# Expert outputs added block by block to the output, instead of kept as block rows and combined at the end

## The diff under test

`y_rows`, its zero fill, the copies to it and the combine at the end are gone. `xt` is stored to the output as soon as it is there. The rows in `xn_rows` are 16 elements longer and carry each row's weight for every expert. For each block GpSimd takes the column of the block's expert from the gathered rows (`share`), gathers the same rows of the output (`part_sum`), VectorE adds share times product, and GpSimd scatters the sums back. A second index table sends unused slots out of bounds, where the scatter drops them. In the loop the gather of the rows of block b + 2 stands behind the scatters of block b. The first `wo` load waits for `tokens_known` and the stored weights instead of `rows_known`.

```diff
-    xn_rows = nc.dram_tensor("xn_rows", [N, D], F32).ap()
-    y_rows = nc.dram_tensor("y_rows", [BMAX * SLOTS, D], F32).ap()
+    xn_rows = nc.dram_tensor("xn_rows", [N, D + X], F32).ap()
...
+        part_sum = at("part_sum", 51200, [P, 2, D])
+        new_sum = at("new_sum", 55296, [P, 2, D])
...
+        claim = sb("claim", [P, 3, 2, NIDX])
+        idx_all = sb("idx_all", [P, NIDX, 4], I32)
...
-            sp.wait_ge(zero_set, 1)
-            sp.dma_start(y_rows[(X - 1) * SLOTS:BMAX * SLOTS, :].rearrange("(p j) d -> p j d", p=SLOTS // 2),
-                         zero_row[0:SLOTS // 2, :].unsqueeze(1).broadcast_to([SLOTS // 2, 2 * (BMAX - X + 1), D])).then_inc(y_zeroed, 16)
...
-                sp.dma_start(xn_rows[t * P:t * P + n, :], xn2[0:n, t % 2, :]).then_inc(st_xn[t % 2], 16)
+                sp.dma_start(xn_rows[t * P:t * P + n, 0:D], xn2[0:n, t % 2, :]).then_inc(st_xn[t % 2], 16)
+                sp.dma_start(out[t * P:t * P + n, :], xt[0:n, t, :]).then_inc(st_x2, 16)
                 if t + 4 < NT:
                     reload(t + 4)
             sp.wait_ge(o_ps, NT)
             load(W1B, 0)
+            sp.wait_ge(gates_ready, 1)
+            gates = gate[:, 1, :].rearrange("p (t e) -> p t e", e=X)
+            sp.dma_start(xn_rows[0:(NT - 1) * P, D:D + X].rearrange("(t p) e -> p t e", p=P), gates[:, 0:NT - 1, :]).then_inc(st_gates, 16)
+            sp.dma_start(xn_rows[(NT - 1) * P:N, D:D + X], gates[0:LAST, NT - 1, :]).then_inc(st_gates, 16)
             sp.wait_ge(blocks_ready, 1)
             last_block = sp.value_load(block_expert[0:1, 32:33], min_val=X - 1, max_val=BMAX - 1)
-            sp.wait_ge(rows_known, 1)
+            sp.wait_ge(tokens_known, 1)
+            sp.wait_ge(st_gates, 32)
...
-            for t in range(NT):
-                sp.wait_ge(comb, t + 1)
-                n = P if t < NT - 1 else LAST
-                sp.dma_start(out[t * P:t * P + n, :], xt[0:n, t, :]).then_inc(st_out, 16)
-            sp.wait_ge(st_out, 16 * NT)
...
+            def rows_at(table, idx, a):
+                n = P if a == 0 else SB
+                return dict(in_=table, out_offset=None, in_offset=bass.IndirectOffsetOnAxis(ap=idx[0:n, a:a + 1], axis=0))
+
             def fetch(b):
                 pool.wait_ge(g_trans, b + 1)
-                g.tensor_copy(idx_now[:, 0:1], idx_all[:, 0, bass.ds(b, 1)]).then_inc(idx_ready, 1)
-                g.tensor_copy(idx_now[0:SB, 1:2], idx_all[0:SB, 1, bass.ds(b, 1)]).then_inc(idx_ready, 1)
-                pool.wait_ge(idx_ready, b * 2 + 2)
+                g.tensor_copy(idx_now[:, :], idx_all[:, bass.ds(b, 1), 0:2].rearrange("p o c -> p (o c)")).then_inc(idx_ready, 1)
+                pool.wait_ge(idx_ready, b + 1)
                 hold(0)
-                g.indirect_dma_start(out=grow[:, 0, :], out_offset=None, in_=xn_rows,
-                                     in_offset=bass.IndirectOffsetOnAxis(ap=idx_now[:, 0:1], axis=0)).then_inc(gath_a, 16)
-                g.indirect_dma_start(out=grow[0:SB, 1, :], out_offset=None, in_=xn_rows,
-                                     in_offset=bass.IndirectOffsetOnAxis(ap=idx_now[0:SB, 1:2], axis=0)).then_inc(gath_b, 16)
+                g.indirect_dma_start(out=grow[:, 0, :], **rows_at(xn_rows, idx_now, 0)).then_inc(gath_a, 16)
+                g.indirect_dma_start(out=grow[0:SB, 1, :], **rows_at(xn_rows, idx_now, 1)).then_inc(gath_b, 16)
+
+            def take_share(b):
+                own = pool.value_load(block_expert[0:1, bass.ds(b, 1)], min_val=0, max_val=X - 1)
+                pool.wait_ge(g_trans, b + 2)
+                g.tensor_copy(share[:, 0:1], grow[:, 0, bass.ds(own + D, 1)]).then_inc(share_ready, 1)
+                g.tensor_copy(share[0:SB, 1:2], grow[0:SB, 1, bass.ds(own + D, 1)]).then_inc(share_ready, 1)
+                pool.wait_ge(share_ready, b * 2 + 2)
+
+            def fetch_sums(b):
+                g.tensor_copy(idx_sum[:, :], idx_all[:, bass.ds(b, 1), :].rearrange("p o c -> p (o c)")).then_inc(sum_idx, 1)
+                pool.wait_ge(sum_idx, b + 1)
+                hold(1)
+                g.indirect_dma_start(out=part_sum[:, 0, :], **rows_at(out, idx_sum, 0)).then_inc(sum_got, 16)
+                g.indirect_dma_start(out=part_sum[0:SB, 1, :], **rows_at(out, idx_sum, 1)).then_inc(sum_got, 16)
+
+            def put_sums(b):
+                for a, n in ((0, P), (1, SB)):
+                    pool.wait_ge(yb_done, b * 2 + 3 + a)
+                    hold(2 + a)
+                    g.indirect_dma_start(out=out, out_offset=bass.IndirectOffsetOnAxis(ap=idx_sum[0:n, 2 + a:3 + a], axis=0),
+                                         in_=new_sum[0:n, a, :], in_offset=None, bounds_check=N - 1, oob_is_err=False).then_inc(sum_put, 16)
 
             pool.wait_ge(slots_ready, 1)
             pool.wait_ge(st_xn[0], 16 * (NT // 2))
             pool.wait_ge(st_xn[1], 16 * (NT // 2))
+            pool.wait_ge(st_gates, 32)
             fetch(0)
+            pool.wait_ge(st_x2, 16 * NT)
+            pool.wait_ge(slots_ready, 2)
+            fetch_sums(0)
             pool.wait_ge(blocks_ready, 1)
             last_block = pool.value_load(block_expert[0:1, 32:33], min_val=X - 1, max_val=BMAX - 1)
-            with pool.Fori(0, last_block + 1) as b:
-                fetch(b + 1)
-
-            pool.wait_ge(rows_known, 1)
-            for piece in (W0A, W1A, W0B):
-                pool.wait_ge(rested[piece], last_block + 1)
-            pool.wait_ge(st_ya, last_block * 16 + 16)
-            pool.wait_ge(st_yb, last_block * 16 + 16)
-            hold(1)
-            for t in range(NT):
-                n = P if t < NT - 1 else LAST
-                g.indirect_dma_start(out=low[0:n, t, :], out_offset=None, in_=y_rows,
-                                     in_offset=bass.IndirectOffsetOnAxis(ap=sloti[0:n, 0, t:t + 1], axis=0)).then_inc(low_got, 16)
-
-            pool.wait_ge(u_ps, last_block * PAIRS + PAIRS)
-            pool.wait_ge(st_ya, last_block * 16 + 32)
-            pool.wait_ge(st_yb, last_block * 16 + 32)
-            hold(2)
-            for t in range(NT):
-                n = P if t < NT - 1 else LAST
-                g.indirect_dma_start(out=ygath[0:n, t, :], out_offset=None, in_=y_rows,
-                                     in_offset=bass.IndirectOffsetOnAxis(ap=sloti[0:n, 1, t:t + 1], axis=0)).then_inc(high_got[t], 16)
+            take_share(0)
+            fetch(1)
+            with pool.Fori(0, last_block) as b:
+                put_sums(b)
+                take_share(b + 1)
+                fetch(b + 2)
+                pool.wait_ge(sum_put, b * 32 + 32)
+                fetch_sums(b + 1)
+            put_sums(last_block)
+            pool.wait_ge(sum_put, last_block * 32 + 32)
...
-            def store_rows(b):
-                act.wait_ge(yb_ps, b + 2)
-                act.wait_ge(st_ya, b * 16 + 16)
-                s.activation(ysb[:, 0, :], ps[:, 6, :], ACT.Copy).then_inc(yb_done, 1)
-                act.wait_ge(yb_done, b * 2 + 4)
-                act.dma_start(y_rows[bass.ds(b * SLOTS, P), :], ysb[:, 0, :]).then_inc(st_ya, 16)
-                act.dma_start(y_rows[bass.ds(b * SLOTS + P, SB), :], ysb[0:SB, 1, :]).then_inc(st_yb, 16)
...
+            V.tensor_tensor(g3(2), g3(4), over(tops[:, 5, :]), ALU.mult)
+            then(V.tensor_tensor(g3(3), g3(5), over(tops[:, 6, :]), ALU.mult))
+            V.tensor_tensor(g3(1), g3(2), g3(3), ALU.add).then_inc(gates_ready, 1)
...
-            V.tensor_copy(idx_all[:, 0, :], ps[:, 7, 0:NIDX])
-            V.tensor_copy(idx_all[0:SB, 1, :], ps[0:SB, 1, 0:NIDX]).then_inc(slots_ready, 1)
+            V.tensor_copy(claim[:, 0, 0, :], ps[:, 7, 0:NIDX])
+            then(V.tensor_copy(claim[0:SB, 0, 1, :], ps[0:SB, 1, 0:NIDX]))
+            table = lambda c: idx_all[:, :, 2 * c:2 * c + 2].rearrange("p n c -> p c n")
+            V.tensor_scalar(table(0), claim[:, 0, :, :], -1.0, 0.0, ALU.add, ALU.max).then_inc(slots_ready, 1)
             then(V.tensor_tensor(rt[:, 5, :], rt[:, 4, :], rt[:, 2, :], ALU.add))
+            V.tensor_scalar(claim[:, 1, :, :], claim[:, 0, :, :], 0.0, N + 1.0, ALU.is_equal, ALU.mult)
+            then(V.tensor_scalar(claim[:, 2, :, :], claim[:, 0, :, :], -1.0, None, ALU.add))
+            V.tensor_tensor(table(1), claim[:, 1, :, :], claim[:, 2, :, :], ALU.add).then_inc(slots_ready, 1)
...
-            then(V.tensor_tensor(part[:, 0, 0, :], slotf[:, 0, :], slotf[:, 1, :], ALU.is_lt))
-            then(V.tensor_scalar(part[:, 0, 1, :], part[:, 0, 0, :], -1.0, 1.0, ALU.mult, ALU.add))
-            V.tensor_tensor(part[:, 1, 0, :], slotf[:, 0, :], slotf[:, 1, :], ALU.min)
-            V.tensor_tensor(part[:, 1, 1, :], slotf[:, 0, :], slotf[:, 1, :], ALU.max)
-            for k in range(2):
-                V.tensor_tensor(part[:, 2, 0, :], tops[:, 5, :], part[:, 0, k, :], ALU.mult)
-                then(V.tensor_tensor(part[:, 2, 1, :], tops[:, 6, :], part[:, 0, 1 - k, :], ALU.mult))
```

(45 more changed lines are left out.)

## What the kernel has to compute

```python
edge_index = jnp.stack([src, dst])
x = x + _L0_gnn_ref(_layernorm(x, axis=-1), 10, 0, edge_index, 0, W1, b1, W2, b2)
x = x + _L0_ffn_ref(_layernorm(x, axis=-1)[None], wg, w0, w1, wo)[0]

def _L0_ffn_ref(x, wg, w0, w1, wo):          # 16 experts, 2 chosen per row
    gate_logits = jnp.einsum('bsd,de->bse', x, wg)
    top_vals, top_idx = jax.lax.top_k(gate_logits, K)
    top_w = jax.nn.softmax(top_vals.astype(jnp.float32), axis=-1).astype(x.dtype)
    dense_w = jnp.sum(jax.nn.one_hot(top_idx, E, dtype=x.dtype) * top_w[..., None], axis=-2)
    out = jnp.zeros_like(x)
    for e in range(E):
        h = jax.nn.silu(x @ w0[e]) * (x @ w1[e])
        out = out + dense_w[..., e:e + 1] * (h @ wo[e])
    return out
```

## Baseline

| | before |
|---|---|
| measured time | 1026.57 us |
| profiled execution: its time / its span | 1026.77 / 1024.8 us |
| TensorE matmul busy | 917.2 us (89%) |
| VectorE / ScalarE / GpSimd busy | 706.6 / 434.6 / 160.6 us |
| 505 to 560 us: TensorE busy, granted clock, DMA share | 26.78 us, 0.57, 0.18 |
| 560 to 600 us: the same | 32.59 us, 0.96, 1.04 |
| 600 to 800 us: the same | 197.54 us, 1.00, 0.83 |
| 800 to 960 us: the same | 160.00 us, 1.00, 0.71 |
| 990 to 1025 us: the same | 9.24 us, 0.68, 0.49 |
| row gathers `grow<-xn_rows`: issues, median issue to landing | 34, 6.1 us |
| zero fill `y_rows<-zero_row` at the start: size, issue to landing | 5376 KB, 19.6 us |

### Profiler output for the unedited kernel

One profiled execution on the slowest core, in us unless ns is written; L12 is line 12 of the kernel. 1 busy time (PEld: TensorE's weight loads), 2 busy tenths in 40 slices (PEclk: granted clock), 3 DMA queues, 4 the chain that ended last, 5 costly groups with the idle time before them and its releaser, 6 DMA issues.

```text
span 1024.8 us, 19124 instructions
## 1 busy us (share of the span) xinstructions
PE 917.2 (89%) x6693; PEld 721.6 (70%) x6710; DVE 706.6 (69%) x1173; ACT 434.6 (42%) x606; POOL 160.6 (16%) x150
## 2 busy tenths in 40 slices
PE   3898887989999999999845789999999999999990
PEld 1444444877777777778745678888888888888880
DVE  7888885846666666658767788776667766666653
ACT  0712214414334434431231777655555665555520
POOL 3000001010000000003205111322222211122244
PEclk9999998999999999999956999999999999999995
DMA  8200000200111111015212999887887777677336
GB/s 257 77 0 0 0 0 1 83 2 2 41 41 41 41 41 41 0 46 180 81 59 90 385 372 321 290 270 250 278 267 239 240 248 253 242 242 244 113 100 218
DMA packets 76573, 145.88 MB, mean 142 GB/s; under 512 B 6352, under 2 KB 10780, under 8 KB 76548
## 3 DMA queue, kind: packets, MB, share of 16 engines
q1 hardware_dynamic: 68404, 125.28, 36.4%
q0 software_dynamic: 4048, 12.92, 4.0%
q10 hardware_dynamic: 4096, 7.34, 1.9%
HBM read 127.56 MB, written 17.97 MB: 142 GB/s over the span
## 4 chain that ended last, share of the span: by engine, by line
PE 75%; DVE 10%; issue 6%; ACT 5%; DMA 2%; DVEq 2%; POOL 1%; ACTq 0%; POOLq 0%; SPq 0%
PE ps L1352 10%; PE ps L1228 7%; PE ps L1239 6%; PE ps L1359 6%; PE ps L1357 6%; PE ps L1141 6%; PE ps L1374 5%; PE ps L1375 5%; PE ps L1378 5%; PE ps L1208 4%; PE ps L1285 4%; PE ps L1225 3%; PE ps L1242 3%; DVE oh_src L781 1%; DVE w_l L1042 1%
## 5 line engine op out<-in xcount | busy, mean ns | idle before, releaser
L1042 DVE TENSOR_TENSOR w_l<-raw,w_r 128x2048 bf16<-128x2048 f32 x96 | 217.9, 2284 | 10.8 <-ACT w_r L629 10.7
L629 ACT ACTIVATE w_r<-raw 128x2048 fp32r<-128x2048 f32 x96 | 181.2, 1907 | 9.2 <-DMA raw<-in_L_ffn_wo 9.2
L1352 PE MATMUL ps<-xT_r,w_r 128*128 128x224 f32 x1024 | 148.3, 288 | 13.8 <-DVE h_f L1073 7.8
L1357 PE MATMUL ps<-xT_l,w_r 128*128 128x0 bf16 x1024 | 156.0, 232 | 0.0
L1359 PE MATMUL ps<-xT_r,w_l 128*128 128x0 bf16 x1024 | 154.7, 234 | 0.0
L1352 PEld LDWEIGHTS ps<-xT_r,w_r 128*128 128x128 f32 x1024 | 127.1, 194 | 13.9 <-DVE h_f L1073 8.4
L1141 PE MATMUL ps<-oh_src,oh_dst 128*128 x588 | 113.2, 348 | 10.8 <-DVE oh_src L781 9.6
L1141 PEld LDWEIGHTS ps<-oh_src,oh_dst 128*128 x588 | 58.1, 99 | 64.4 <-issue 27.3
L1374 PE MATMUL ps<-w_r,hT_r 128*128 128x512 f32 x232 | 101.5, 438 | 1.7 <-DVE hT_l L1079 1.7
L1357 PEld LDWEIGHTS ps<-xT_l,w_r 128*128 128x128 bf16 x1024 | 96.7, 98 | 3.0
L781 DVE TENSOR_SCALAR oh_src<-iota_n,ecol 128x1250 f16 x196 | 98.1, 545 | 0.0
(11 more groups left out here) (261 smaller groups left out, 1506.4 us busy)
## 6 DMA issues: line engine op xcount, KB each, us to landing
raw<-in_L_ffn_w SPq DMA_DIRECT2D x64, 1024.0 KB, 6.9
raw<-in_L_ffn_wo SPq DMA_DIRECT2D x32, 1024.0 KB, 5.2
raw<-in_L_gnn_W SPq DMA_DIRECT2D x16, 512.0 KB, 3.9
y_rows<-zero_row SPq DMA_DIRECT2D x1, 5376.0 KB, 19.6
y_rows<-ysb ACTq DMA_DIRECT2D x16, 256.0 KB, 4.7
y_rows<-ysb ACTq DMA_DIRECT2D x16, 192.0 KB, 4.6
x_in<-in_x SPq DMA_DIRECT2D x1, 2304.0 KB
x_re<-in_x SPq DMA_DIRECT2D x9, 256.0 KB, 3.1
```

The costliest lines, as they stand in the source:

```text
L629: s.activation(w_r[:, m, half, :], raw[piece][:, :], ACT.Copy).then_inc(rounded[piece], 1)
L1042: V.tensor_tensor(w_l[:, m, half, :], raw[piece][:, :], w_r[:, m, half, :].bitcast(F32), ALU.subtract).then_inc(rested[piece], 1)
L1352: T.matmul(into(j), w_r[:, mat, half, lo:lo + P], xT_r[:, k, :], start=j == 0 and k == 0, stop=False)
L1357: T.matmul(into(j).shape_from_register(wide), w_top[:, mat, half, 2 * lo + 1:2 * (lo + P):2], xT_l[:, k, :].shape_from_register(wide), sta ...
```

## Measured

About level: a run takes 0.23% more time than it did.

The changed kernel takes 1030.1 us (median of 20 runs, 1026.63 to 1032.08). Timed beside it, the kernel before takes 1027.68 us (20 runs, 1025.47 to 1028.9). The ratio is 1.0023, with a 95% interval of 1.0015 to 1.0031: slower by about 0.2%. The profiled execution has a span of 1028.2 us, against 1024.8 before.

A forecast was written before the change was run, and what follows sets the result against it. TensorE, always busy in the late expert loop, was taken to bound the kernel. 1026.6 - 16.5 (tail) - 6 (start) + 1.5 (added arithmetic) + 5 (loop stalls) gave about 1010 us, range 997 to 1032.

The forecast's parts named there:

- What bounds the kernel: Expert loop: TensorE busy 160 of 160 us (800 to 960), so only tail, loop start or TensorE waits move the end.
- The tail: After the last product: two sums, two scatter issues and a landing end about 9 us behind it, not 25; 16 to 17 less.
- The start: Before the loop: first down-projection weights wait for `tokens_known`, some 10 us earlier; 6 us back, 1.5 us lost to added arithmetic.
- the added arithmetic: Ahead of the loop: added index and gate arithmetic, counted as 1.5 us lost.
- The loop: Row gather queues on GpSimd behind two scatters and two share copies; late blocks just make it, stalls 5 us in all.
- The term of 5 us: In the loop: stalls in all, counted because early blocks are shorter and an issue there took 5.07 us.
- my 18.3: Late block of the loop: us from block's end to the next transposes (909.25 to 927.57), by which rows must land.
- My own 17 us: GpSimd chain after a block's end: sums 1, scatters 3, share copies 3, index copy and first issue 4, second landing 6.1.
- the early issue of 5.07 us: Early blocks of the loop: an issue there took 5.07 us, cited for counting 5 us of stalls in all.
- The strongest way to the other side: In the loop: GpSimd chain some 20 us, not 17; all 15 blocks wait 2 to 3 us; about 1040 us; slower 0.20.

## Review

### Why the prediction was wrong

I forecast 1010 us, some 16 us less than before, and the kernel takes 1030.1 us, 2.4 us more than the kernel before beside it. That 1030.1 lies inside my range of 997 to 1032 us is no merit: the direction was wrong, and I gave an unchanged time a chance of 0.06.

**The main cause.** The change puts the gather of the next rows, on GpSimd, behind two scatters and two copies of the block before. From the end of an early block to the rows at hand this takes 17 to 21 us, and TensorE wants the rows after 11 to 16. Blocks 1 to 5 lose 21.4 us: TensorE waits for gathered rows 20.3 us in all, 10.5 us in the worst case. Part of these 17 to 21 us is GpSimd standing still beside VectorE's subtractions of 2.28 us: behind block 0 it took 14.7 us from its first row to the issue of the gather. With the gather issued ahead of the scatters, and the same traffic, the last block ended 13.2 us earlier and the kernel took 1018.45 us instead of 1030.1. With GpSimd's order kept and VectorE's operation cut to one input and 1.28 us, those 14.7 us became 5.3 and TensorE's waits for rows fell from 20.3 to 2.3 us; the last block ended with that of the kernel before with the same cut (989.62 and 989.48 us), and the change was worth 11.3 us.

**What bounds the kernel: half right.** I argued from TensorE's 160 busy us of 160 between 800 and 960 us. There the blocks do lose nothing. Blocks 1 to 5 are another stage: the first of them lasts 22.6 us before (584.10 to 606.69), VectorE is busy 19.8 of the 23 us from 584 to 607, and there the loss arose.

**The tail: right, and over-valued.** I forecast an end 9 us behind the last product, and 16 to 17 us saved. It was 14.2 us behind and gave 11.2. The sums, the issues and the landing were over sooner than the 9 us that I had for them, as far as the DMA engines show it: they fall silent at about 1020 us, 6 us behind the start of the sums. What I left out is some 8 us between GpSimd's last instruction and the end of the span. With the last wait moved to SyncE these were 8.35 us behind the last issue. The kernel before has 8.2 us there (its last gather issue ends at 1016.60, its span at 1024.8), and with the wait of its first down weights relaxed 7.3 us (1009.34 and 1016.6). So the stretch is not of one fixed length, and whether it sets the end with the old tail was not tried.

**The start: right, and under-valued.** I counted 6 us from the earlier load of the first down weights, less 1.5 us for the added arithmetic. The changed kernel was 6.75 us ahead at block 0, and the arithmetic did not show: the last table is written at 545.5 us in both profiles, because the routing began 0.7 us earlier (519.36 against 520.08) and took 0.7 us longer. The wait alone, in the kernel before, gave 8.0 us at every block and 1018.94 us.

**The loop: the step that failed.** I added up some 17 us from a block's end to the landing of the second gather, held them against 18.3 us in a late block, and allowed 5 us of stalls in all. The mechanism was named rightly, and so was its place, the early blocks. The term of 5 us was mis-sized: the loop lost 21.4.

First, I had no number for the time that an early block leaves. TensorE's timeline of the kernel before has it, for the transposes behind the blocks that end at 606.69 and 909.25:

```profile
618.22 0.61 PE L1325 MATMUL ps<-ident,grow 128*128 128x128 f32 x4
...
926.46 0.60 PE L1325 MATMUL ps<-ident,grow 128*128 128x128 f32 x4
```

That is 11.5 us in the early block and 17.2 in the late one (my 18.3 went to GpSimd's copy behind the transposes). For blocks 0 to 5 of the kernel before it is 11.0, 11.5, 12.1, 15.3, 15.8 and 16.1 us. My own 17 us held against these come to some 20 us of waits, an estimate from the rows of the kernel before, and four times what I allowed.

Second, the chain was longer than 17 us, behind block 0 above all, where VectorE stood in its way. From a block's end to the transposes of the second tile the changed kernel took at most 20.8 us behind block 0, then 17.3, 19.3, 17.3 and 17.2. For the two scatters I took 3 us; behind block 0 they took from 578.96 to 589.39, 10.4 us. The second gather was issued 16.9 us behind the block's end (577.35 to 594.25) and landed after that, where I had the landing itself at 17. I had priced the scatters like the calm issues of the late blocks, and had let the early issue of 5.07 us that I quoted count for a few us of stalls only. Issues of that length are a mark of VectorE, not of busy DMA engines: with a third of the weight traffic taken out, the issues took 3.95 and 3.89 us as before, and the kernel was only about 3 us faster. With VectorE's operation cut to 1.28 us none took more than 2.0 us.

I also left out what a wait does to TensorE's clock. In the windows of the changed kernel around the stall before block 3 ends, the granted clock falls from 0.97 to 0.50, which is 1.2 of 2.4 GHz, when TensorE resumes:

```profile
640.00:645.00 5.00, 5.00 (x66) 4.82 (x64) 4.05 (x5) 4.04 (x4) 4.46 (x5) 1.00 0.87 286
645.00:650.00 5.00, 0.71 (x5) 0.42 (x4) 3.36 (x3) 1.07 (x2) 3.18 (x4) 0.97 0.94 276
650.00:655.00 5.00, 4.42 (x13) 3.03 (x14) 1.83 (x3) 3.48 (x4) 0.00 (x0) 0.50 0.89 312
655.00:660.00 5.00, 5.00 (x20) 3.19 (x19) 3.82 (x2) 1.09 (x1) 0.00 (x0) 0.84 0.45 142
```

The first products of the four pairs of down products, first at the low clock and then at full speed, in TensorE's timeline of the changed kernel:

```profile
651.18 0.78 PE L1355 MATMUL ps<-w_r,hT_r 128*128 128x512 f32 x1
...
656.12 0.81 PE L1355 MATMUL ps<-w_r,hT_r 128*128 128x512 f32 x1
...
659.06 0.58 PE L1355 MATMUL ps<-w_r,hT_r 128*128 128x512 f32 x1
...
661.79 0.58 PE L1355 MATMUL ps<-w_r,hT_r 128*128 128x512 f32 x1
```

The first pair takes 4.94 us (651.18 to 656.12), the third 2.73 (659.06 to 661.79), so a wait of 4.9 us for the rows (3.62 and 1.25 in that timeline) costs more than 2 us on top. The Trainium skill says the same of such a pause in "TensorE: Matmul & The Clock Gate", in its part on the clock gate: an idle TensorE drops to 1.2 GHz and starts its next work there. The trace agrees (0.50 granted from 650 to 655 us). The wait and the clock together make some 7 of the 9.7 us that block 3 loses; the rest I cannot assign.

**The strongest way to the other side** was the right one, a GpSimd chain that is too long and makes TensorE wait for its rows. Its size was wrong the other way: I had every one of 15 blocks wait 2 to 3 us and the time at 1040 us, while the waits fell on five blocks only, the longest of them 10.5 us, and the late blocks kept their pace.

### What to carry to other kernels

Before work is put in front of a gather on GpSimd, add up GpSimd's rows from the stretch where VectorE is busiest, and hold the sum against the time that the shortest block leaves, not against the calm blocks at the end; an issue that takes 4 or 5 us instead of 1 is to be held against VectorE's rows of the same microseconds first, and against the DMA share second. Reordering such a chain only moves the lateness to its last member: the gather of the rows came in time and the gather of the sums came late. And look for the one wait that a large change happens to relax: here a single semaphore, alone, was worth 9 us, while the change around it, with its shorter tail, still cost more than that.

### What the runs showed of the hardware

- VectorE operations with two inputs in SBUF (`w_l` 2.28 us, `hT_l` 0.61 us) held up GpSimd's column operations and its indirect issues: a one-column operation of 0.19 us took 2.38 us, a one-column copy 2.50, the issue of an indirect DMA up to 3.96 us in the changed kernel and 5.07 in the kernel before, where it takes 0.92 to 1.02 alone. The Trainium skill, in "SBUF — State Buffer", section "Who interferes with whom", says that such an instruction contends with a GpSimd instruction that reads SBUF, and the rows of the copies agree. It goes on that a probe did not show `tensor_tensor` stalling DMA, and marks its reason as inferred; here the first indirect issue behind block 0 took 3.96 us and ended 0.91 us behind a pair, so for these issues the measurement decides.
- An operation of VectorE with one such input and a column of factors (`w_l<-raw,tiny`, 1.28 us) held up GpSimd too: a one-column copy took 1.28 us beside it and ended with it.
- The DMA engines were silent about 3 us after the start of the last scatter's issue (1017.04 to about 1020 us), but 8.35 us passed between the last instruction of GpSimd and the end of the program when GpSimd waited for nothing more. With the gathers and stores of the old tail it was 7.3 and 8.2 us.
- DMA engines at 0.66 instead of 0.90 busy left the length of an indirect issue as it was (3.95 against 3.96 us).
